# Reordering the opening of a transformer layer: value weight products and their loads moved into the loop, small loads on ScalarE's queue, compressed keys ahead of the first fold

## The chip, the cores and the metric

The kernel runs on all 8 cores of one Trainium2 chip. Each core computes one of eight sequences; nothing is exchanged. The metric is device time in microseconds of the slowest core, median of several runs.

## The reference

One layer in float32 per sequence `x` (256 tokens x 256): attention with compressed keys and values (16 heads, causal), residual and layer norm, then a gated feed-forward of 1024, residual and layer norm.

```python
q = (x @ Wq.T)                       # 16 heads x (128 without position + 64 rotary)
ckv = x @ Wkva.T                     # 64 compressed + 64 rotary key columns
kv = rms_norm(ckv[:, :64], weight) @ Wkvb.T      # per head: 128 key, 128 value
q_pe, k_pe = rotate(q_pe, cos, sin), rotate(ckv[:, 64:], cos, sin)
attn = softmax(causal(q_full @ k_full.T * 192 ** -0.5))
x = layernorm(x + (attn @ v) @ Wo.T)
x = layernorm(x + (silu(x @ w_gate.T) * (x @ w_up.T)) @ w_down.T)
```

## The kernel before

Weights are folded on TensorE: for each of the 8 head pairs `s`, `fold_a(s)` multiplies the query weights with the key half of `Wkvb`, and `fold_b(s)` the value half with `Wo`, so that attention works on the 128 compressed columns `ckv` alone. Products that need float32 accuracy are split in a high and a low part (`three`: three fast products); ScalarE makes the high parts, VectorE the low ones, GpSimd those of the rotary weights (`rope_parts`) and the normalisation of the probabilities. SyncE's queue loads `wa` (448 KB per pair, 4 buffers), `wb` (352 KB per pair, 3 buffers) and the feed-forward weights `wff` (512 KB, 3 buffers), in program order, a load waiting until its buffer is free. Every engine executes its own list in order. In the opening TensorE makes the `ckv` columns and their transpose `kt`, and the queries and scores of the first pairs; the loop over pairs then does transposes of the probabilities of pair s, scores of s+2, queries of s+3, `fold_a` of s+4, a `fold_b`, and the values of s. After it come the output projection and the feed-forward.

Of the kernel before, what the change touches and what calls it, by code (L numbers as in the profile page):

```python
# [21 lines left out]
P = 128  # L22
# [6 lines left out]
NP = NH // 2  # L29
NJ = FF // P  # L30
NL = 4
ND = 2
WF = 2 * 2 * NC * P
A_SLOTS, B_SLOTS, F_SLOTS = 4, 3, 3

B_PAIR = {0: 2, 2: 3, 4: 4, 5: 5, 6: 6, 7: 7}

PROJECTED = {NP - 2: [0, 1], NP - 1: [2]}
SCALE = float(DQ) ** -0.5
# [12 lines left out]
def layer(nc, x, xt_in, wkva, norm_w, cos_sin, wa, wb, wff, out):  # L52
    with ExitStack() as ctx:
# [15 lines left out]
        cs = sb("cs", [ROPE, 2])  # L69
# [132 lines left out]
        @block.sync  # L202
        def _(sp):
            def load_a(s):
                if s >= A_SLOTS:
                    sp.wait_ge(a_done, s - A_SLOTS + 1)
                    sp.wait_ge(pe_lo_ready, s - A_SLOTS + 1)
                sp.dma_start(wa_raw[:, s % A_SLOTS, :], wa[s]).then_inc(wa_loaded[s], 16)

            def load_b(s):  # L210
                if s >= B_SLOTS:
                    sp.wait_ge(b_done, s - B_SLOTS + 1)
                sp.dma_start(wb_raw[:, s % B_SLOTS, :], wb[s]).then_inc(wb_loaded[s], 16)

            def load_f(i):
                if i >= F_SLOTS:
                    sp.wait_ge(gu_lo_ready, 2 * (i - F_SLOTS + 1))
                sp.dma_start(ff_raw[:, i % F_SLOTS, :], wff[i]).then_inc(ff_loaded[i], 16)

            sp.dma_start(cs[:, :], cos_sin).then_inc(cs_loaded, 16)  # L220
            sp.dma_start(wkva_raw[:, :], wkva).then_inc(wkva_loaded, 16)
            load_a(0)
            sp.dma_start(xt[:, :, :], xt_in).then_inc(xt_loaded, 16)
            load_a(1)
            sp.dma_start(normw[:, :], norm_w.rearrange("(a n) -> a n", a=1).partition_broadcast(P))\
                .then_inc(normw_loaded, 16)
            load_a(2)
            load_b(0)
            load_a(3)
            load_b(1)  # L230
            load_a(4)
            load_f(0)
            load_a(5)
            load_b(2)
            load_a(6)
            load_b(3)
            load_f(1)
            load_a(7)
            sp.dma_start(x_res[:, :, :], x.rearrange("(t p) c -> p t c", p=P)).then_inc(x_loaded, 16)
            load_f(2)  # L240
            for s in range(B_SLOTS + 1, NP):
                load_b(s)
            for i in range(F_SLOTS, NL + ND):
                load_f(i)
            for t in range(NT):
                sp.wait_ge(y_ready, t + 1)
                sp.dma_start(out[t * P:(t + 1) * P, :], y[:, t, :]).then_inc(stored, 16)
            sp.wait_ge(stored, 16 * NT)

        @block.tensor  # L250
        def _(pe):
# [122 lines left out]
                last = nc.tensor.matmul(wkva_ps[:, c * P:(c + 1) * P], wkva_raw[:, c * P:(c + 1) * P], kfold[:, :],  # L374
                                        start=True, stop=True)
            last.then_inc(wkva_done, 1)
            fold_a(0)
            pe.wait_ge(wkvat_ready, 1)
            pe.wait_ge(xt_loaded, 16)
            for t in range(NT):  # L380
                for c in range(NC):
                    last = nc.tensor.matmul(ckv_ps[:, t * P:(t + 1) * P], xt[:, c, t * P:(t + 1) * P], wkvat[:, c, :],
                                            start=(c == 0), stop=(c == NC - 1))
            last.then_inc(ckv_done, 1)
            queries(0)
            fold_a(1)
            pe.wait_ge(c_ready, 1)
# [1 line left out]
            for t in range(NT):  # L389
                last = nc.tensor.transpose(kt_ps[:, t * P:(t + 1) * P], ckv[:, t, :], ident[:, :])  # L390
            last.then_inc(kt_done, 1)
            fold_b(0)
            fold_a(2)
            queries(1)
            pe.wait_ge(kt_lo_ready, 1)
            scores(0)
            fold_a(3)
            scores(1)
            queries(2)

            for s in range(NP):
                transposes(s)
                if s == 0:
                    fold_b(1)
                if s + 2 < NP:
                    scores(s + 2)
                if s + 3 < NP:
                    queries(s + 3)
                if s + 4 < NP:
                    fold_a(s + 4)  # L410
                if s in B_PAIR:
                    fold_b(B_PAIR[s])
                if s == NP - 3:
                    pe.wait_ge(q_lo_ready, NP)
                    pe.wait_ge(x_loaded, 16)
                    for t in range(NT):
                        residual(out_ps, x_res, t)
                if s in PROJECTED:
                    project(PROJECTED[s])
                values(s)  # L420
# [34 lines left out]
        def _(act):  # L455
# [3 lines left out]
            def fold_hi(s):  # L459
                act.wait_ge(a_done, s + 1)  # L460
                copy(a_fold(a_hi, s), fold_of_ps()).then_inc(a_hi_ready, 1)

            def q_parts(s):
                act.wait_ge(q_done, s + 1)
                copy(q0[:, s % 2, :, :], q_bank(s)[:, :, 0:P])
                copy(q1_hi[:, s % 2, :, :], q_bank(s)[:, :, P:S]).then_inc(q_act_ready, 1)
# [26 lines left out]
                copy(chunk_of(ff_hi, j), raw_of(j)).then_inc(gu_hi_ready, 1)  # L493


            act.wait_ge(xt_loaded, 16)
            copy(xt_hi[:, :, :], xt[:, :, :]).then_inc(xt_hi_ready, 1)
            fold_hi(0)
            act.wait_ge(ckv_done, 1)
            for t in range(NT):  # L500
                last = nc.scalar.activation(squares[:, t, :], ckv_ps[:, t * P:t * P + LORA], ACT.Square,
# [1 line left out]
            last.then_inc(ssq_ready, 1)  # L503
            copy(ckv[:, :, LORA:P], ckv_ps[:, 0:NT * P].rearrange("p (t d) -> p t d", t=NT)[:, :, LORA:P])\
                .then_inc(ckv_ready, 1)
            q_parts(0)
            fold_hi(1)
            act.wait_ge(kt_done, 1)
            copy(kt[:, :], kt_ps[:, 0:P])
            copy(kt_hi[:, :], kt_ps[:, 0:S]).then_inc(kt_hi_ready, 1)  # L510
            b_high(0)
            fold_hi(2)
            q_parts(1)
            for h in range(2):
                exps(0, h)
            fold_hi(3)
            exps(1, 0)
            q_parts(2)
            exps(1, 1)

            for s in range(NP):
                for h in range(2):
                    pt_high(s, h)
                if s >= 1:
                    o_low_half(s - 1)
                else:
                    b_high(1)
                if s < NP - 3:
                    gate_up_high(s)
                    for h in range(2):  # L530
                        exps(s + 2, h)
                    q_parts(s + 3)
                    if s + 4 < NP:
                        fold_hi(s + 4)
                    if s in B_PAIR:
                        b_high(B_PAIR[s])
                else:

                    if s + 2 < NP:
                        exps(s + 2, 0)  # L540
                    b_high(s)
                    if s + 2 < NP:
                        exps(s + 2, 1)
                    gate_up_high(s)
# [20 lines left out]
        def _(dve):  # L565
# [83 lines left out]
            nc.vector.tensor_copy(wkvat[:, :, :], wkva_ps[:, 0:NC * P]).then_inc(wkvat_ready, 1)  # L649
            dve.wait_ge(xt_hi_ready, 1)  # L650
            low(xt_lo[:, :, :], xt[:, :, :], xt_hi[:, :, :]).then_inc(xt_lo_ready, 1)
            fold_lo(0)
            dve.wait_ge(ssq_ready, 1)
            nc.vector.tensor_scalar(msq[:, :], ssq[:, :], 1.0 / LORA, RMS_EPS, ALU.mult, ALU.add).then_inc(msq_ready, 1)
            dve.wait_ge(normw_loaded, 16)
            dve.wait_ge(ckv_ready, 1)
            dve.wait_ge(rms_ready, 1)
# [5 lines left out]
            fold_lo(1)  # L663
            dve.wait_ge(kt_hi_ready, 1)
            low(kt_lo[:, :], kt_ps[:, 0:S], kt_hi[:, :]).then_inc(kt_lo_ready, 1)
            b_low(0)
            fold_lo(2)
            maxima(0, 0)
            q_low(1)
            maxima(0, 1)  # L670
            for h in range(2):
                row_reciprocals(0, h)
            for h in range(2):
                maxima(1, h)
            fold_lo(3)
            q_low(2)
            for h in range(2):
                row_reciprocals(1, h)

            for s in range(NP):  # L680
                pt_low(s, 0)
                if s < NP - 3:
                    maxima(s + 2, 0)
                    pt_low(s, 1)
                    maxima(s + 2, 1)
                    if s >= 1:
                        o_add(s - 1)
                    else:
                        b_low(1)
                    gate_up_low(s)  # L690
                    for h in range(2):
                        row_reciprocals(s + 2, h)
                    q_low(s + 3)
                    if s + 4 < NP:
                        fold_lo(s + 4)
                    if s in B_PAIR:
                        b_low(B_PAIR[s])
                else:
                    if s + 2 < NP:
                        maxima(s + 2, 0)  # L700
                        o_add(s - 1)
                        pt_low(s, 1)
                        maxima(s + 2, 1)
                        b_low(s)
                        for h in range(2):
                            row_reciprocals(s + 2, h)
                    else:
                        pt_low(s, 1)
                        o_add(s - 1)
                        b_low(s)  # L710
                    gate_up_low(s)
# [152 lines left out]
```

## Time and profile before

| | before |
|---|---|
| timed, median of 3 runs (lowest to highest) | 96.08 us (95.97 to 96.81) |
| profiled execution, span of the slowest core (2) | 93.6 us |
| spans of the 8 cores | 88.1 to 93.6 us |
| TensorE busy on core 2 | 83.0 us (89%) |
| VectorE, ScalarE, GpSimd busy | 58.6, 51.1, 46.1 us |
| loaded from memory | 10.39 MB |

The record gives the profiled execution only by its span, from the first to the last instruction of a core; the time of a run is taken outside and is longer. The page, cut to what matters (each digit is the busy share of a fortieth of the span, 2.34 us, in tenths; PEclk is the clock granted to TensorE, in tenths of full speed):

```profile
span 93.6 us, 1830 instructions; the slowest of 8 cores (88.1 to 93.6 us)
...
PE   4967932999999999999999999999989999999920
...
PEclk9999996558999999999999999999999999999999
DMA  0984299999918970001300096150000000000003
...
PE 73%; DMA 12%; DVE 4%; SPq 3%; issue 3%; POOL 1%; POOLq 1%
...
L332 PE MATMUL b_ps<-wb_raw 128*128 128x256 f32 x32 | 9.4, 419 | 2.4 <-DMA wb_raw<-wb_dram 2.4
...
wa_raw<-wa_dram SPq DMA_DIRECT2D x8, 448.0 KB, 8.3
...
wb_raw<-wb_dram SPq DMA_DIRECT2D x8, 352.0 KB, 6.6
...
normw<-norm_w_dram SPq DMA_DIRECT2D x1, 32.0 KB, 9.0
```

In the lines of groups, the figures behind the bar are total busy time in us, mean ns of one, and the idle time before them with what ended it. In the lines of transfers, the last number is the median us from issue to landing.

### The profile page before, as it was taken

What the parts mean: (1) busy time and instruction counts of PE and PEld (TensorE: products, weight loads), DVE (VectorE), ACT (ScalarE), POOL (GpSimd) and SP (SyncE); (2) the same over time, 40 slices, a digit from 0 to 9 for tenths busy, and PEclk for the clock granted to TensorE, in tenths of its full rate; (3) what the DMA queues carried; (4) which work ended last, traced back from release to release, by engine and by line L of the source; (5) the groups of instructions that cost most, each with busy time, mean ns of one, the idle gap of its engine ahead of it and who ended that gap; (6) DMA issues with size and microseconds to landing.
All of it is one profiled execution on the core that took longest, in us unless ns stands there. A gap on an engine that the chain in (4) does not pass through costs nothing.

```text
span 93.6 us, 1830 instructions; the slowest of 8 cores (88.1 to 93.6 us)
## 1 busy us (share of the span) xinstructions
PE 83.0 (89%) x601; PEld 78.1 (83%) x601; DVE 58.6 (63%) x199; ACT 51.1 (55%) x156; POOL 46.1 (49%) x89
## 2 busy tenths in 40 slices
PE   4967932999999999999999999999989999999920
PEld 4856912899989999999999898999976999999910
DVE  1224051113668879897889897899475389884360
ACT  5005340113899979997999987968103154561000
POOL 6113734000579571989858587663259993000220
PEclk9999996558999999999999999999999999999999
DMA  0984299999918970001300096150000000000003
GB/s 0 195 234 137 47 302 311 322 338 300 367 76 234 353 252 8 7 0 22 132 0 0 0 333 266 28 207 0 0 0 7 0 0 3 0 0 7 0 0 112
DMA packets 4249, 10.77 MB, mean 115 GB/s; under 512 B 656, under 2 KB 1296, under 8 KB 4240
## 3 DMA queue, kind: packets, MB, share of 16 engines
q1 hardware_dynamic: 4240, 10.65, 35.8%
q8 instruction: 5, 0.08, 0.4%
q14 instruction: 4, 0.03, 0.1%
HBM read 10.39 MB, written 0.26 MB: 114 GB/s over the span
## 4 chain that ended last, share of the span: by engine, by line
PE 73%; DMA 12%; DVE 4%; SPq 3%; issue 3%; POOL 1%; POOLq 1%
DMA wb_raw<-wb_dram 12%; PE b_ps L332 9%; PE a_ps L269 6%; PE t_ps L305 6%; PE o_ps L322 6%; PE s_ps L294 4%; PE q_ps L254 4%; PE q_ps L255 4%; PE q_ps L253 4%; PE s_ps L439 2%; PE t_ps L440 2%; PE s_ps L440 2%; PE s_ps L444 2%; PE t_ps L444 2%; PE s_ps L253 2%
## 5 line engine op out<-in xcount | busy, mean ns | idle before, releaser
L764 POOL TENSOR_SCALAR prob<-prob,rrow 128x128 f32<-128x128 f32 (+1 forms) x32 | 13.6, 443 | 11.1 <-DVE rrow L593 11.1
L472 ACT ACTIVATE prob<-prob,nmax 128x128 f32<-128x128 f32 (+1 forms) x32 | 14.2, 445 | 1.8 <-DVE nmax L586 1.8
L332 PE MATMUL b_ps<-wb_raw 128*128 128x256 f32 x32 | 9.4, 419 | 2.4 <-DMA wb_raw<-wb_dram 2.4
L586 DVE CUSTOM_DVE_ANT_0 prob<-s_ps,mask 128x128 f32<-128x128 f32 (+1 forms) x32 | 9.9, 351 | 2.3 <-PE s_ps L255 2.3
L569 DVE TENSOR_TENSOR pt_lo<-t_ps,pt_hi 128x384 fp32r<-128x384 f32 x16 | 8.7, 555 | 2.2 <-ACT pt_hi L457 1.9
L269 PEld LDWEIGHTS a_ps<-wa_raw 128*128 128x128 f32 x64 | 8.8, 210 | 1.3 <-DMA wa_raw<-wa_dram 1.1
L269 PE MATMUL a_ps<-wa_raw 128*128 128x64 f32 x64 | 8.9, 287 | 0.9 <-DMA wa_raw<-wa_dram 0.9
L777 POOL TENSOR_TENSOR rstd<-vareps,mhalf 128x1 f32<-128x1 f32 x4 | 2.2, 551 | 14.6 <-DVE vareps L627 14.6
L743 POOL TENSOR_SCALAR o_hi<-o_sum 128x256 fp32r<-128x256 f32 x7 | 4.8, 687 | 8.8 <-DVE o_sum L605 8.8
L332 PEld LDWEIGHTS b_ps<-wb_raw 128*128 128x128 f32 x32 | 6.0, 207 | 3.2 <-DMA wb_raw<-wb_dram 2.6
L253 PE MATMUL q_ps<-xt_hi,a_hi 128*128 128x256 f32 x28 | 8.0, 284 | 0.6 <-DVE xt_lo L569 0.6
L457 ACT ACTIVATE pt_hi<-t_ps 128x384 fp32r<-128x384 f32 x16 | 6.9, 486 | 2.5 <-PE t_ps L305 2.2
L255 PE MATMUL q_ps<-xt_hi,a_lo 128*128 128x256 f32 x28 | 7.9, 282 | 0.0
L254 PE MATMUL q_ps<-xt_lo,a_hi 128*128 128x256 f32 x28 | 7.9, 282 | 0.0
L305 PE MATMUL t_ps<-ident,prob 128*128 128x128 f32 x48 | 6.5, 272 | 0.0
L294 PE MATMUL s_ps<-kt,q 128*128 128x128 f32 x32 | 6.5, 284 | 0.0
L260 PE MATMUL t_ps<-warm 128*128 128x256 f32 x29 | 5.3, 342 | 1.2 <-DVE warm L635 1.2
L746 POOL TENSOR_TENSOR a_lo<-wa_raw,a_hi 128x256 fp32r<-128x256 f32 x8 | 5.9, 734 | 0.7
L746 POOL TENSOR_TENSOR o_lo<-o_sum,o_hi 128x256 fp32r<-128x256 f32 x7 | 5.8, 831 | 0.6
L472 ACT ACTIVATION_READ_ACCUMULATOR prob<-prob,nmax 128x1 f32 x32 | 6.0, 188 | 0.0
L253 PEld LDWEIGHTS q_ps<-xt_hi,a_hi 128*128 128x128 f32 x28 | 5.3, 190 | 0.7 <-DVE xt_lo L569 0.7
L260 PEld LDWEIGHTS t_ps<-warm 128*128 128x128 f32 x29 | 4.7, 242 | 1.4 <-DVE warm L635 1.2
(153 smaller groups left out, 262.9 us busy)
## 6 DMA issues: line engine op xcount, KB each, us to landing
wa_raw<-wa_dram SPq DMA_DIRECT2D x8, 448.0 KB, 8.3
ff_raw<-wff_dram SPq DMA_DIRECT2D x6, 512.0 KB, 6.0
wb_raw<-wb_dram SPq DMA_DIRECT2D x8, 352.0 KB, 6.6
xt<-xt_dram SPq DMA_DIRECT2D x1, 256.0 KB, 5.3
x_res<-x_dram SPq DMA_DIRECT2D x1, 256.0 KB, 3.8
out_dram<-y SPq DMA_DIRECT2D x2, 128.0 KB, 1.7
wkva_raw<-wkva_dram SPq DMA_DIRECT2D x1, 128.0 KB, 2.4
normw<-norm_w_dram SPq DMA_DIRECT2D x1, 32.0 KB, 9.0
```

The source lines that it names most:

```text
L253: nc.tensor.matmul(ps, w_hi, m_hi, start=start, stop=False)
L254: nc.tensor.matmul(ps, w_hi, m_lo, start=False, stop=False)
L255: return nc.tensor.matmul(ps, w_lo, m_hi, start=False, stop=stop)
L260: nc.tensor.matmul(ps[:, 0:S], warm[:, 0:P], warm[:, :], start=True, stop=True)
L269: last = nc.tensor.matmul(a_ps[:, at:at + LORA], wa_raw[:, s % A_SLOTS, h * HID + c * P:h * HID + (c + 1) * P], wa_raw[:, s % A_SLOTS, WA_ ...
L294: nc.tensor.matmul(s_ps[h][:, 0:P], q0[:, i, h, :], kt[:, :], start=True, stop=True)
L305: last = nc.tensor.transpose(t_ps[h][:, i * P:(i + 1) * P], prob[:, s % 2, h, i * P:(i + 1) * P], ident[:, :])
L332: last = nc.tensor.matmul(b_ps[:, 0:HID], wb_raw[:, s % B_SLOTS, h * LORA:h * LORA + P], wb_raw[:, s % B_SLOTS, WB_O + h * HID:WB_O + (h + ...
L472: last = nc.scalar.activation(prob[:, i, h, cols], prob[:, i, h, cols], ACT.Exp, bias=nmax[:, i, h, t:t + 1], scale=-1.0, accum_out=rowsum ...
L586: last = nc.vector.tensor_tensor_reduce(out=prob[:, i, h, cols], in0=s_ps[h][:, cols], in1=mask[:, (1 - t) * P:2 * P], scale=-SCALE, scala ...
L746: return nc.gpsimd.tensor_tensor(to, of, high.bitcast(F32), ALU.subtract)
L764: last = nc.gpsimd.tensor_scalar(prob[:, i, h, cols], prob[:, i, h, cols], rrow[:, i, h, t:t + 1], 1.0, ALU.mult, ALU.mult)
```

## The change

`fold_b(0)` and `fold_b(1)`, with their splits on ScalarE and VectorE, leave the opening: `fold_b(s)` now stands in turn s of the loop. Their loads follow later in the queue. The loads of `cs` and `normw` are issued by ScalarE. The `ckv` product stands ahead of `fold_a(0)`, followed by four filler products on zeros (`keep_busy`). `queries(1)` and `queries(2)` stand one place earlier, ahead of `fold_a(2)` and `scores(1)`, and the splits on ScalarE and VectorE follow the new order.

```diff
-B_PAIR = {0: 2, 2: 3, 4: 4, 5: 5, 6: 6, 7: 7}
@@ SyncE
-            sp.dma_start(cs[:, :], cos_sin).then_inc(cs_loaded, 16)
             sp.dma_start(wkva_raw[:, :], wkva).then_inc(wkva_loaded, 16)
-            load_a(0)
             sp.dma_start(xt[:, :, :], xt_in).then_inc(xt_loaded, 16)
-            load_a(1)
-            sp.dma_start(normw[:, :], ...partition_broadcast(P)).then_inc(normw_loaded, 16)
-            load_a(2)
+            for s in range(5):
+                load_a(s)
             load_b(0)
-            load_a(3)
-            load_b(1)
-            load_a(4)
             load_f(0)
             load_a(5)
+            load_b(1)
+            load_a(6)
             load_b(2)
-            load_a(6)
-            load_b(3)
             load_f(1)
             load_a(7)
+            load_b(3)
             sp.dma_start(x_res[:, :, :], ...).then_inc(x_loaded, 16)
             load_f(2)
-            for s in range(B_SLOTS + 1, NP):
-                load_b(s)
-            for i in range(F_SLOTS, NL + ND):
-                load_f(i)
+            load_b(4)
+            load_b(5)
+            load_f(3)
+            load_b(6)
+            load_b(7)
+            load_f(4)
+            load_f(5)
@@ TensorE
-            fold_a(0)
             ... ckv products ...
             last.then_inc(ckv_done, 1)
+            fold_a(0)
+            keep_busy(4, t_ps[0])
             queries(0)
             fold_a(1)
             ... transposes of ckv into kt_ps ...
-            fold_b(0)
+            queries(1)
             fold_a(2)
-            queries(1)
             pe.wait_ge(kt_lo_ready, 1)
             scores(0)
+            queries(2)
+            scores(1)
             fold_a(3)
-            scores(1)
-            queries(2)
             for s in range(NP):
                 transposes(s)
-                if s == 0:
-                    fold_b(1)
                 ...
-                if s in B_PAIR:
-                    fold_b(B_PAIR[s])
+                fold_b(s)
@@ ScalarE (VectorE alike, with low parts)
+            act.dma_start(cs[:, :], cos_sin).then_inc(cs_loaded, 16)
+            act.dma_start(normw[:, :], ...partition_broadcast(P)).then_inc(normw_loaded, 16)
             act.wait_ge(xt_loaded, 16)
             copy(xt_hi[:, :, :], xt[:, :, :]).then_inc(xt_hi_ready, 1)
-            fold_hi(0)
             ... squares, ckv ...
+            fold_hi(0)
             q_parts(0)
             fold_hi(1)
             ... kt, kt_hi ...
-            b_high(0)
+            q_parts(1)
             fold_hi(2)
-            q_parts(1)
             for h in range(2):
                 exps(0, h)
+            q_parts(2)
+            for h in range(2):
+                exps(1, h)
             fold_hi(3)
-            exps(1, 0)
-            q_parts(2)
-            exps(1, 1)
             ... in the loop: b_high(s) once in each turn
```

## Rows read from the trace of the kernel before

**Rows 1.** Core 2: timeline of TensorE (start, us, tile, idle before), then windows 15.7-21.7, 26.4-80.
```profile
15.70 2.07 PE L332 MATMUL b_ps<-wb_raw 128*128 128x256 f32 x4 [2.37 <-DMA wb_raw<-wb_dram]
...
26.38 0.82 PE L305 MATMUL t_ps<-ident,prob 128*128 128x128 f32 x6
...
15.70:21.70 6.00, 6.00 (x24) 5.64 (x25) 0.85 (x2) 0.77 (x2) 0.00 (x0) 0.51 1.01 324
...
26.40:80.00 53.60, 53.15 (x403) 50.17 (x402) 42.96 (x143) 39.34 (x120) 36.62 (x62) 1.00 0.25 82
```
**Rows 2.** Core 1: timeline of TensorE.
```profile
12.93 1.13 PE L332 MATMUL b_ps<-wb_raw 128*128 128x256 f32 x4 [0.80 <-DMA wb_raw<-wb_dram]
...
20.86 0.82 PE L305 MATMUL t_ps<-ident,prob 128*128 128x128 f32 x6
```
**Rows 3.** Cores: span and mean granted TensorE clock of each.
```profile
core 1: 88.2 us, clock 1.000
core 2: 93.6 us, clock 0.962
```

More of the change, by code:

```diff
@@ L218, in load_f @@
                 sp.dma_start(ff_raw[:, i % F_SLOTS, :], wff[i]).then_inc(ff_loaded[i], 16)
-            sp.dma_start(cs[:, :], cos_sin).then_inc(cs_loaded, 16)
             sp.dma_start(wkva_raw[:, :], wkva).then_inc(wkva_loaded, 16)
-            load_a(0)
             sp.dma_start(xt[:, :, :], xt_in).then_inc(xt_loaded, 16)
-            load_a(1)
-            sp.dma_start(normw[:, :], norm_w.rearrange("(a n) -> a n", a=1).partition_broadcast(P))\
-                .then_inc(normw_loaded, 16)
-            load_a(2)
+            for s in range(5):
+                load_a(s)
             load_b(0)
-            load_a(3)
-            load_b(1)
-            load_a(4)
             load_f(0)
             load_a(5)
+            load_b(1)
+            load_a(6)
             load_b(2)
-            load_a(6)
-            load_b(3)
             load_f(1)
             load_a(7)
+            load_b(3)
             sp.dma_start(x_res[:, :, :], x.rearrange("(t p) c -> p t c", p=P)).then_inc(x_loaded, 16)
             load_f(2)
-            for s in range(B_SLOTS + 1, NP):
-                load_b(s)
-            for i in range(F_SLOTS, NL + ND):
-                load_f(i)
+            load_b(4)
[5 more added lines that the diff above has]
+            load_f(5)
             for t in range(NT):
@@ L493, in gate_up_high @@
                 copy(chunk_of(ff_hi, j), raw_of(j)).then_inc(gu_hi_ready, 1)
+            act.dma_start(cs[:, :], cos_sin).then_inc(cs_loaded, 16)
+            act.dma_start(normw[:, :], norm_w.rearrange("(a n) -> a n", a=1).partition_broadcast(P))\
+                .then_inc(normw_loaded, 16)
             act.wait_ge(xt_loaded, 16)
             copy(xt_hi[:, :, :], xt[:, :, :]).then_inc(xt_hi_ready, 1)
-            fold_hi(0)
             act.wait_ge(ckv_done, 1)
@@ L525, in _ @@
                     o_low_half(s - 1)
-                else:
-                    b_high(1)
                 if s < NP - 3:
@@ L534, in _ @@
                         fold_hi(s + 4)
-                    if s in B_PAIR:
-                        b_high(B_PAIR[s])
+                    b_high(s)
                 else:
@@ L651, in _ @@
             low(xt_lo[:, :, :], xt[:, :, :], xt_hi[:, :, :]).then_inc(xt_lo_ready, 1)
-            fold_lo(0)
             dve.wait_ge(ssq_ready, 1)
             nc.vector.tensor_scalar(msq[:, :], ssq[:, :], 1.0 / LORA, RMS_EPS, ALU.mult, ALU.add).then_inc(msq_ready, 1)
+            fold_lo(0)
             dve.wait_ge(normw_loaded, 16)
@@ L665, in _ @@
             low(kt_lo[:, :], kt_ps[:, 0:S], kt_hi[:, :]).then_inc(kt_lo_ready, 1)
-            b_low(0)
+            q_low(1)
             fold_lo(2)
-            maxima(0, 0)
-            q_low(1)
-            maxima(0, 1)
+            for h in range(2):
+                maxima(0, h)
             for h in range(2):
                 row_reciprocals(0, h)
+            q_low(2)
             for h in range(2):
                 maxima(1, h)
-            fold_lo(3)
-            q_low(2)
             for h in range(2):
                 row_reciprocals(1, h)
+            fold_lo(3)
             for s in range(NP):
@@ L687, in _ @@
                         o_add(s - 1)
-                    else:
-                        b_low(1)
                     gate_up_low(s)
@@ L695, in _ @@
                         fold_lo(s + 4)
-                    if s in B_PAIR:
-                        b_low(B_PAIR[s])
+                    b_low(s)
                 else:
```

## The prediction

> TensorE bounds this kernel once its loop over head pairs has begun: on the slowest core it is busy 53.15 of the 53.6 us from 26.4 to 80 us. The opening decides when that loop starts. There the slowest core first stands 2.37 us until the first value weights land, because the product that reads them was placed ahead of everything else, and then runs at a granted clock of 0.51 (the lower level, 1.2 GHz) for 6 us; the loop's first transposes start at 26.38 us [rows 1]. A core of the same execution whose weights landed earlier waited 0.80 us, kept its clock at 1.000, began its loop at 20.86 us [rows 2] and ended at 88.2 us instead of 93.6 [rows 3].
>
> The change takes that product out of the opening, puts its load behind five key weight loads, and moves two small loads off the long queue. So TensorE should meet neither the 2.37 us wait nor the clock drop behind it. The slow cores should then begin their loops near 21 us, as the fast one did: 26.38 - 20.86 = 5.5 us earlier [rows 1, 2]. Not all is kept. The value product, 1.0 us for its pair at the full clock, only moves into the loop, where TensorE has no gaps; four filler products add about 0.5; the first key fold now waits for a load that is one place further back. I estimate 1.0 us given back: 93.6 - 5.5 + 1.0 = 89.1 us of span. The timed median stands 2.5 us over the slowest span (96.08 against 93.6), so 91.6.
>
> The fast cores gain next to nothing, perhaps lose half a microsecond; since the slowest core counts, that hardly matters.
>
> The strongest way to a slower result: loads still stall on some cores between 8 and 11 us, now with the first fold and all queries behind them and the small loads held up behind ScalarE's 1.28 us table load, so the clock falls over a longer stretch and the time is 97.5 us.
>
> Predicted: 91.6 us, range 89.8 to 94.6; chances 0.87 faster, 0.07 within 1%, 0.06 slower.

## The result, and the profile after

The changed kernel takes 97.52 us (median of 4 runs, 96.94 to 97.80), the kernel before 96.09 (4 runs, 95.97 to 96.81): a ratio of 1.0132, 95% interval 1.0077 to 1.0186. It is slower by about 1.3%, where 91.6 us had been forecast. The kernel before spreads more than this: in 19 further runs beside the experiments it took 94.27 to 97.84 us (median 95.98), in 7 on another chip 94.77 to 96.88 (median 96.37). The profiled execution of the changed kernel took 97.76 us; the span of its slowest core, now core 7, is 96.0 us, so a run's time stands 1.8 us over the slowest span. That holds for every run with both figures, of either kernel (1.75 to 1.91 us). One run of one kernel below (105.1 us, granted clock 0.84 to 0.86 on cores 0 to 3) fell in a slower state of the chip and is left out.

The page after:

```profile
span 96.0 us, 1838 instructions; the slowest of 8 cores (91.9 to 96.0 us)
...
PE   5898299889996999999999999999998999999920
...
PEclk9999999999999999999999999999999999999999
DMA  2716968959945076310905065060000000000003
...
wa_raw<-wa_dram SPq DMA_DIRECT2D x8, 448.0 KB, 7.3
...
wb_raw<-wb_dram SPq DMA_DIRECT2D x8, 352.0 KB, 3.7
...
normw<-norm_w_dram ACTq DMA_DIRECT2D x1, 32.0 KB, 8.3
```

The wait for the value weights is gone from the list of groups, and `wb` lands 3.7 us after its issue instead of 6.6. Yet the fastest core went from 88.1 to 91.9 us too: what was lost, all cores lost. Note the PEclk line, which is all nines: it is not to be believed for the opening, as the matmuls' own durations show next.

TensorE on core 7 after (start, duration, line and tiles, count, idle before and what ended it):

```profile
4.33 0.79 PE L364 MATMUL o_ps<-rope 64*128 64x128 f32 x2 [0.43 <-DVE rope L635]
...
7.63 2.08 PE L376 MATMUL t_ps<-wkvat,xt 128*128 128x128 f32 x8 [0.52 <-DVE wkvat L640]
11.60 1.97 PE L264 MATMUL a_ps<-wa_raw 128*128 128x64 f32 x8 [1.89 <-DMA wa_raw<-wa_dram]
14.54 0.55 PE L248 MATMUL q_ps<-xt_hi,a_hi 128*128 128x256 f32 x1
14.90 0.41 PE L249 MATMUL q_ps<-xt_lo,a_hi 128*128 128x256 f32 x1
15.11 0.41 PE L250 MATMUL q_ps<-xt_hi,a_lo 128*128 128x256 f32 x1
...
19.48 0.35 PE L248 MATMUL o_ps<-xt_hi,a_hi 128*128 128x256 f32 x1 [0.76 <-issue]
...
19.91 0.28 PE L248 MATMUL o_ps<-xt_hi,a_hi 128*128 128x256 f32 x1
20.03 0.28 PE L249 MATMUL o_ps<-xt_lo,a_hi 128*128 128x256 f32 x1
...
26.61 0.83 PE L300 MATMUL t_ps<-ident,prob 128*128 128x128 f32 x6
...
29.74 0.36 PE L248 MATMUL q_ps<-xt_hi,a_hi 128*128 128x256 f32 x1 [1.14 <-DVE a_lo L560]
```

The same product, 128x256, follows its neighbour after 0.21 us at 15 us and after 0.12 us at 20 us: up to 17.8 us this core ran at the lower clock (1.2 GHz). The record of the clock first has an entry at its rise, so a core that starts low is shown as full speed. The ckv products took 2.08 us, and the first fold began at 11.60 us and took 1.97. The answers to the same lines before, on the slowest core there (core 2):

```profile
7.80 1.13 PE L382 MATMUL t_ps<-wkvat,xt 128*128 128x128 f32 x8
9.48 0.36 PE L253 MATMUL q_ps<-xt_hi,a_hi 128*128 128x256 f32 x1 [0.55 <-DVE xt_lo L569]
```

So queries began at 9.48 us and now begin at 14.54. The loop's first transposes begin at 26.61 us against 26.38 [rows 1], after which the span takes 69.4 us more (96.0 - 26.61) against 67.2 (93.6 - 26.38). Two losses are thus to be explained: an opening that gained nothing from the wait it lost (queries 5.1 us later, and 12.1 us from there to the loop instead of 16.9), and 2.2 us behind it.

The transfers show the larger part of the first. Windows of one us on core 7 after (the last three columns: clock, DMA share, GB/s):

```profile
4.00:5.00 1.00, 0.68 (x2) 0.49 (x2) 0.38 (x2) 0.00 (x0) 0.00 (x0) 1.00 0.40 73
5.00:6.00 1.00, 1.00 (x5) 0.96 (x5) 0.23 (x1) 0.00 (x0) 0.00 (x0) 1.00 0.19 34
6.00:7.00 1.00, 1.00 (x6) 0.82 (x4) 0.00 (x0) 0.63 (x1) 0.00 (x0) 1.00 0.10 40
7.00:8.00 1.00, 0.48 (x2) 0.37 (x2) 0.84 (x2) 0.00 (x0) 0.00 (x0) 1.00 0.33 80
8.00:9.00 1.00, 1.00 (x6) 1.00 (x6) 0.18 (x1) 0.00 (x0) 0.00 (x0) 1.00 0.62 102
9.00:10.00 1.00, 0.71 (x4) 0.41 (x2) 0.00 (x0) 0.25 (x3) 0.00 (x0) 1.00 0.97 334
```

And on core 2 before:

```profile
7.00:8.00 1.00, 0.92 (x9) 0.82 (x9) 0.00 (x0) 0.32 (x1) 0.79 (x2) 1.00 0.94 284
8.00:9.00 1.00, 0.93 (x8) 0.73 (x7) 0.65 (x2) 0.63 (x3) 0.00 (x0) 1.00 0.12 43
9.00:10.00 1.00, 0.52 (x4) 0.55 (x5) 0.54 (x3) 0.65 (x5) 0.24 (x1) 1.00 0.03 9
10.00:11.00 1.00, 1.00 (x11) 1.00 (x10) 0.00 (x0) 0.00 (x0) 0.92 (x3) 1.00 0.04 12
11.00:12.00 1.00, 0.99 (x10) 0.85 (x8) 0.00 (x0) 0.66 (x2) 0.69 (x1) 1.00 0.68 168
```

There is the same hole in both, 3 to 5 us long. Before it stood at 8 to 11 us on four of the eight cores (21 to 74 GB/s from 8 to 11 us on cores 0, 2, 4, 7; 283 to 330 on the others). After it stands at 4 to 7 us on all eight (44 to 148 GB/s against 189 to 264 before in the same stretch). In the records of the single packets it coincides with the load of `normw`, 128 packets that all read the same 256 bytes: they pass between 7.4 and 12.0 us on the cores that had the hole before, in 1.3 to 3.0 us on the others, and from about 3.3 to between 7.2 and 10.4 us on all cores after.

### The profile page after: what moved, and what is told of

Read it like the earlier page. It is cut to its first block, busy times and chain, and to the rows that moved or that the text cites. A ratio compares the mean times of both kernels' runs of the same rounds, so it can differ in the third digit from the quotient of the medians.

```text
span 96.0 us, 1838 instructions; the slowest of 8 cores (91.9 to 96.0 us)
## 1 busy us (share of the span) xinstructions
PE 85.4 (89%) x605; PEld 80.4 (84%) x605; DVE 58.7 (61%) x199; ACT 51.0 (53%) x156; POOL 45.9 (48%) x89
## 4 chain that ended last, share of the span: by engine, by line
PE 69%; DMA 10%; DVE 6%; ACT 5%; issue 4%; POOL 1%; SPq 1%; POOLq 1%
DMA wa_raw<-wa_dram 10%; PE a_ps L264 8%; PE b_ps L327 7%; PE o_ps L317 5%; PE q_ps L248 5%; PE t_ps L300 5%; PE q_ps L249 4%; PE q_ps L250 4%; ACT prob L464 4%; PE s_ps L289 2%; PE s_ps L431 2%; PE t_ps L431 2%; PE t_ps L436 2%; PE s_ps L436 2%; PE t_ps L432 2%
## 5 line engine op out<-in xcount | busy, mean ns | idle before, releaser
L464 ACT ACTIVATE prob<-prob,nmax 128x128 f32<-128x128 f32 (+1 forms) x32 | 14.1, 444 | 3.1 <-DVE nmax L577 3.0
L248 PE MATMUL q_ps<-xt_hi,a_hi 128*128 128x256 f32 x28 | 8.7, 311 | 1.2 <-DVE a_lo L560 1.1
L327 PE MATMUL b_ps<-wb_raw 128*128 128x256 f32 x32 | 8.4, 386 | 0.0
L249 PE MATMUL q_ps<-xt_lo,a_hi 128*128 128x256 f32 x28 | 8.4, 301 | 0.0
L250 PE MATMUL q_ps<-xt_hi,a_lo 128*128 128x256 f32 x28 | 8.4, 301 | 0.0
L255 PE MATMUL t_ps<-warm 128*128 128x256 f32 x33 | 7.0, 373 | 1.2 <-DVE warm L626 1.2
L730 POOL TENSOR_SCALAR a_hi<-wa_raw 128x256 fp32r<-128x256 f32 x8 | 3.2, 405 | 9.0 <-DMA wa_raw<-wa_dram 9.0
L248 PEld LDWEIGHTS q_ps<-xt_hi,a_hi 128*128 128x128 f32 x28 | 5.8, 208 | 1.7 <-issue 1.6
L255 PEld LDWEIGHTS t_ps<-warm 128*128 128x128 f32 x33 | 6.1, 269 | 1.4 <-DVE warm L626 1.2
```

Of the source, the lines that this page charges most:

```text
L248: nc.tensor.matmul(ps, w_hi, m_hi, start=start, stop=False)
L249: nc.tensor.matmul(ps, w_hi, m_lo, start=False, stop=False)
L250: return nc.tensor.matmul(ps, w_lo, m_hi, start=False, stop=stop)
L255: nc.tensor.matmul(ps[:, 0:S], warm[:, 0:P], warm[:, :], start=True, stop=True)
L327: last = nc.tensor.matmul(b_ps[:, 0:HID], wb_raw[:, s % B_SLOTS, h * LORA:h * LORA + P], wb_raw[:, s % B_SLOTS, WB_O + h * HID:WB_O + (h + ...
L464: last = nc.scalar.activation(prob[:, i, h, cols], prob[:, i, h, cols], ACT.Exp, bias=nmax[:, i, h, t:t + 1], scale=-1.0, accum_out=rowsum ...
```

## The experiments

Three theories. A: the early load of `normw` opens the hole ahead of everything the opening needs, and `cs`, 0.9 us later on ScalarE's queue, delays the first products; so the weights are late and the clock stays low, and the time goes up. B: the order on TensorE, ckv ahead of the first fold, makes the gaps, and the small loads are incidental. C: apart from both, the loop got a new wait, the 1.14 us at 29.74 us above.

### Small loads put back in the changed kernel

```diff
+            sp.dma_start(cs[:, :], cos_sin).then_inc(cs_loaded, 16)
             sp.dma_start(wkva_raw[:, :], wkva).then_inc(wkva_loaded, 16)
             sp.dma_start(xt[:, :, :], xt_in).then_inc(xt_loaded, 16)
-            for s in range(5):
+            for s in range(2):
                 load_a(s)
+            sp.dma_start(normw[:, :], ...).then_inc(normw_loaded, 16)
+            for s in range(2, 5):
+                load_a(s)
@@ ScalarE
-            act.dma_start(cs[:, :], cos_sin)...
-            act.dma_start(normw[:, :], ...)...
```

> The changed kernel with one part undone: the loads of cs and normw are issued by SyncE again, cs first and normw behind the second key weight load. Theory A (the early broadcast of normw holds up all transfers from 4 to 7 us and more, and cs comes about 1 us later, so the first key weights land at 8.2 to 11.6 us and TensorE keeps the lower clock until 11 to 18 us): the first fold starts near 8 us, the clock rises near 5 to 6 us, the loop starts near 21 us on most cores, and the time is 92 to 93.5 us. Theory B (the order on TensorE, the ckv products ahead of the first fold, is what leaves the gaps and the low clock; the small loads are incidental): the low clock stays in the opening and the time stays within 1 us of 97.5.

Measured: 94.85 us (94.59 to 94.87), 0.9835 of the kernel before (0.9799 to 0.9871). That is 2.7 us less than with the whole change, so B as stated falls; but it is 1.4 us above the top of the range that A gave (92 to 93.5). Its timeline of TensorE shows why. On core 7, the slowest, and on core 4:

```profile
3.82 0.79 PE L369 MATMUL o_ps<-rope 64*128 64x128 f32 x2
...
7.13 2.08 PE L381 MATMUL t_ps<-wkvat,xt 128*128 128x128 f32 x8 [0.52 <-DVE wkvat L642]
...
23.42 0.83 PE L305 MATMUL t_ps<-ident,prob 128*128 128x128 f32 x6
```

```profile
6.88 1.16 PE L381 MATMUL t_ps<-wkvat,xt 128*128 128x128 f32 x8 [0.52 <-DVE wkvat L642]
...
20.49 0.83 PE L305 MATMUL t_ps<-ident,prob 128*128 128x128 f32 x6
```

Five cores had the full clock at the ckv products (1.16 us) and began the loop at 20.5 to 21.8 us, three had not (2.08 us) and began it at 23.1 to 23.4. The slowest core counts. The lower clock can thus last without the small loads in front; in the whole change it lasted on all eight cores.

### Small loads moved alone, in the kernel before

```diff
@@ SyncE
-            sp.dma_start(cs[:, :], cos_sin).then_inc(cs_loaded, 16)
-            sp.dma_start(normw[:, :], ...).then_inc(normw_loaded, 16)
@@ ScalarE
+            act.dma_start(cs[:, :], cos_sin).then_inc(cs_loaded, 16)
+            act.dma_start(normw[:, :], ...).then_inc(normw_loaded, 16)
             act.wait_ge(xt_loaded, 16)
```

> The kernel before with one part of the change alone: cs and normw are issued by ScalarE at its start, nothing else moved. Theory A: transfers fall to a trickle between 4 and 7 us here too, the first fold starts at 8.5 us or later on every core instead of 6.5 to 7.7, the clock rises late, and the time is 98 to 100 us. Theory B: within 1 us of 96.1.

Measured: 93.62 us (93.32 to 94.07), 0.9729 of before (0.9672 to 0.9786): faster by 2.7%, the opposite of what A expected. Its slowest core (5) shows both sides of the move:

```profile
7.41 1.10 PE L266 MATMUL a_ps<-wa_raw 128*128 128x64 f32 x8 [1.25 <-DMA wa_raw<-wa_dram]
10.12 2.05 PE L379 MATMUL t_ps<-wkvat,xt 128*128 128x128 f32 x8 [1.61 <-DMA xt<-xt_dram]
15.95 0.39 PE L387 MATMUL t_ps<-ident,ckv 128*128 128x128 f32 x2
24.18 0.82 PE L302 MATMUL t_ps<-ident,prob 128*128 128x128 f32 x6
```

The hole stands early (its core 5 moved 46 GB/s from 5 to 6 us) and delays `xt`, as A says. But from 7 us on the transfers of that core run at 288 to 370 GB/s, and no core waits for the value weights any more: the 2.37 us wait [rows 1] is gone without touching the product that waited, and the loop starts at 20.9 to 24.2 us instead of 20.7 to 26.4. That is so although all eight cores ran the ckv products at the lower clock (2.02 to 2.05 us). So each part of the change may be a gain that the other one also brings.

### norm_w as 128 rows in memory

```diff
-            act.dma_start(normw[:, :], norm_w.rearrange("(a n) -> a n", a=1).partition_broadcast(P))
+            act.dma_start(normw[:, :], norm_w)
@@ inputs
-    "norm_w": np.asarray(L0_attn_kv_a_norm_weight)
+    "norm_w": np.broadcast_to(np.asarray(L0_attn_kv_a_norm_weight), (P, LORA))
```

> The changed kernel, but norm_w lies in memory as 128 equal rows, so the load of normw is no longer 128 reads of the same 256 bytes; the queue, the place and the 128 packets of 256 bytes are as in the change. If it is the reading of one address by all partitions that stops the other transfers, the rate stays near 250 to 300 GB/s from 4 to 7 us, the first key weights land by 8 us and the time is 93 to 95 us. If small packets as such, or the second queue, stop them, the trickle stays and the time is 97 to 98 us. Theory B expects 97 to 98 us too.

Measured: 96.38 us (95.77 to 96.78, 10 runs), 1.0043 of before (0.9999 to 1.0086). The traffic does what the first case says: same queue, place and packets, but distinct addresses, and `normw` lands 4.5 to 5.7 us after its issue instead of 6.4 to 9.5. On its slowest core:

```profile
4.79 0.79 PE L364 MATMUL o_ps<-rope 64*128 64x128 f32 x2 [0.90 <-DVE rope L635]
...
12.76 0.55 PE L248 MATMUL q_ps<-xt_hi,a_hi 128*128 128x256 f32 x1
```

```profile
4.00:5.00 1.00, 0.21 (x1) 0.21 (x2) 0.63 (x3) 0.40 (x1) 0.00 (x0) 1.00 1.10 284
5.00:6.00 1.00, 1.00 (x4) 0.78 (x5) 0.23 (x1) 0.23 (x1) 0.00 (x0) 1.00 0.86 228
6.00:7.00 1.00, 1.00 (x7) 1.00 (x7) 0.00 (x0) 0.00 (x0) 0.00 (x0) 1.00 0.94 309
```

The hole is gone on all cores (189 to 274 GB/s from 4 to 7 us), so it is the reading of one address by all partitions that all but stops the other transfers, not the small packets or the second queue. The time fell by 1.1 us only, not by the 2.5 to 4.5 expected: `cs` still came late, TensorE waited 0.90 us for it here, and six of eight cores kept the low clock until 10.9 us or longer. The two cores that did not (1 and 5) ended at 89.4 and 89.5 us, the other six at 91.9 to 94.7. The late `cs` explains most of what is left to the kernel with both small loads put back (96.38 against 94.85 us): on the slowest core of each, the rotation product starts at 4.79 against 3.82 us and the queries at 12.76 against 11.79, both 0.97 us later, and the clock rises at 16.4 against 14.1, so the loop starts 1.6 us later. `cs` was not moved alone; this share is read from the rows.

### The split of the fourth fold one place earlier

```diff
@@ ScalarE
-            for h in range(2):
-                exps(1, h)
+            exps(1, 0)
             fold_hi(3)
+            exps(1, 1)
@@ VectorE
-            for h in range(2):
-                row_reciprocals(1, h)
+            row_reciprocals(1, 0)
             fold_lo(3)
+            row_reciprocals(1, 1)
```

> The changed kernel with the split of the fourth key fold one place earlier on ScalarE and VectorE (between the two exponentials of pair 1, and between its two reciprocals). Theory C (beside the opening, the change has put a wait of 1.1 us in the first turn of the loop, where TensorE's queries of pair 3 wait for that split): the wait falls to 0.3 us or less and the time falls by 0.5 to 1.0 us, to about 96.7. If another wait takes its place, for the probabilities, the time stays within 0.3 us of 97.5.

Measured: 96.77 us (96.37 to 97.02, 10 runs), 1.0151 of before (1.0097 to 1.0204), 0.75 us less than with the whole change. The wait is 0.36 us instead of 1.14, as C says:

```profile
28.58 0.36 PE L248 MATMUL q_ps<-xt_hi,a_hi 128*128 128x256 f32 x1 [0.36 <-DVE a_lo L560]
```

### The order of the opening undone, and the later part alone

With A short of its number and the two gains perhaps the same one, two more kernels complete the table. In the first, the first key weights load ahead of `xt` and the first fold and its splits stand ahead of the ckv products; the small loads stay on ScalarE's queue.

```diff
             sp.dma_start(wkva_raw[:, :], wkva).then_inc(wkva_loaded, 16)
+            load_a(0)
             sp.dma_start(xt[:, :, :], xt_in).then_inc(xt_loaded, 16)
-            for s in range(5):
+            for s in range(1, 5):
                 load_a(s)
@@ TensorE
             last.then_inc(wkva_done, 1)
+            fold_a(0)
             ... ckv products ...
-            fold_a(0)
             keep_busy(4, t_ps[0])
```

> The changed kernel with its opening order undone: the first key weights load ahead of xt and the first fold and its split stand ahead of the ckv products again; cs and normw stay on ScalarE's queue, and the fillers and all that follows stay as changed. Theory A' (each part alone helps, but together the late transfers meet an order in which the first fold, its two splits and the queries stand in a row behind the last of them): the queries of pair 0 start at 10 to 12.6 us, as with the small loads moved alone, instead of 12 to 14.5, the loop starts 1.5 to 2 us earlier, and the time is 95 to 96 us. Theory A'' (late transfers alone, whatever the order): 97 to 98 us.

Measured: 96.19 us (median of 3 runs, 95.82 to 96.41; kernel before beside it 94.77 to 96.88, median 96.37). That is 1.3 us less than with the whole change, a little above the range that A' gave. The queries of its slowest core (1) began at 13.84 us and its loop at 25.02 us. About 1 us of that is the four fillers, which A' did not price:

```profile
11.14 2.05 PE L378 MATMUL t_ps<-wkvat,xt 128*128 128x128 f32 x8 [1.95 <-DMA xt<-xt_dram]
12.84 1.20 PE L256 MATMUL t_ps<-warm 128*128 128x256 f32 x4
```

From the ckv products to the queries it took 2.70 us here, and 1.70 on the slowest core with the small loads moved alone (10.12 to 11.82), which has no fillers; the splits that the queries need were ready at 12.7 us. In the whole change the split of the first fold was ready only at 14.44 us and the fillers ended at 14.54: there they filled a wait.

The second is the kernel before with the later part alone: small loads, first fold and opening loads as before, no fillers; `fold_b(s)` in turn s, its loads and the new order of queries, scores and splits as changed.

```diff
@@ against the changed kernel: the edits of the kernel just above and of
@@ the one with the small loads put back, and
-            keep_busy(4, t_ps[0])
             queries(0)
```

> The kernel before with the later part of the change alone: the value products and their loads moved into the loop, with the new order of queries, scores and splits from the transposes of ckv on; small loads, first fold and fillers as before. If the value load at the front of TensorE's list was what delayed the loop on the slow cores, no core waits for it, the loop starts at 20.5 to 23 us on every core, and with the 69.4 us from the loop's start to the end that the changed kernel takes (67.2 before) the time is 93 to 94.5 us. If the transfers' stall at 8 to 11 us or the clock delays the loop as before without it, the time is 97 to 98 us.

Measured: 94.38 us (94.19 to 94.76; kernel before beside it 94.77 to 96.88, median 96.37). All four runs lie below all seven of the kernel before, if only just; by medians that is 2%, against its shortest runs 0.4 us. No core waits for value weights, the loop starts at 19.6 to 23.1 us, and the span from there is 69.3 us on the slowest core. So the forecast's wait goes away when its part is made alone. That core (6) still shows the new wait:

```profile
26.19 0.36 PE L253 MATMUL q_ps<-xt_hi,a_hi 128*128 128x256 f32 x1 [1.15 <-DVE a_lo L561]
```

Its clock shows what one execution is worth. TensorE's list up to the first queries is that of the kernel before. Core 3 stood idle 1.27 us ahead of its first fold here, as core 3 of the kernel before did:

```profile
7.89 1.97 PE L269 MATMUL a_ps<-wa_raw 128*128 128x64 f32 x8 [1.27 <-DMA wa_raw<-wa_dram]
```

```profile
7.68 1.10 PE L269 MATMUL a_ps<-wa_raw 128*128 128x64 f32 x8 [1.27 <-DMA wa_raw<-wa_dram]
```

The one has the full clock from 13.7 us on, the other from 6.0.

All together, from the slowest core's timeline in each profiled execution, us (the first three kernels have no fillers ahead of the queries, the others four):

| kernel | first fold | queries | loop starts | from there | span | median |
|---|---|---|---|---|---|---|
| before | 6.62 | 9.48 | 26.38 | 67.2 | 93.6 | 96.1 |
| small loads alone | 7.41 | 11.82 | 24.18 | 67.3 | 91.5 | 93.6 |
| later part alone | 7.67 | 11.11 | 23.06 | 69.3 | 92.4 | 94.4 |
| both, opening order as before | 7.22 | 13.84 | 25.02 | 69.4 | 94.4 | 96.2 |
| later part and opening order, no small loads | 9.00 | 11.79 | 23.42 | 69.7 | 93.1 | 94.9 |
| the whole change | 11.60 | 14.54 | 26.61 | 69.4 | 96.0 | 97.5 |

## Why the prediction was wrong

The forecast was 91.6 us, and 97.52 was measured, 1.3% slower than before. It expected the slowest core to start its loop over head pairs 5.5 us earlier; it started 0.2 us later, at 26.61 us instead of 26.38. The main cause: the loads of `normw` (the same 256 bytes read by 128 partitions) and of `cs` were moved to the front. With these two alone put back, the changed kernel took 94.85 us instead of 97.5. On the slowest core the first queries began 5.1 us later (14.54 us instead of 9.48), 2.7 of it by the small loads (11.79 with them put back) and the rest by the new order and the lower clock. That used up the 4.8 us gained between the queries and the loop, where the 2.4 us wait for the first value weights and the low clock behind it are gone. Another 2.2 us were added behind the loop's start.

**The value product at the front delays the slow cores: right.** With the product and its loads moved and the opening otherwise left as it was, the kernel took 94.4 us beside 96.4 for the kernel before (seven runs, 94.8 to 96.9), and no core waited for value weights.

**Moving the small loads costs nothing: wrong, and this step failed first.** The forecast said only that they leave the long queue. `normw` passes while all other transfers nearly stop. Before, that hole lay at 8 to 11 us on four cores; after, at 4 to 7 us on all eight, in front of `xt` and the first key weights, and the first fold of the slowest core began at 11.60 us instead of 6.62. With `norm_w` laid out as 128 rows the hole was gone (284, 228 and 309 GB/s from 4 to 7 us on that kernel's slowest core, against 73, 34 and 40 on the changed kernel's) and the time 1.1 us lower. `cs` landed 2.2 to 3.4 us after its issue instead of 1.9 to 2.0, and TensorE now waited 0.43 us for what is made of it. The remaining 1.5 us of the 2.7 go mostly with this: between the kernel with 128 rows and the one with both loads put back, the slowest core's rotation product and queries differ by 0.97 us each and its loop start by 1.6. The hole was visible before: 9 to 43 GB/s at 8 to 11 us on the slowest core, with `normw` landing 9.0 us after its issue. It was not tied to its cause.

**The clock drop is avoided: wrong.** The fall at about 15 us is gone, but the start now runs on at the lower clock until 11 to 18 us on all cores, where before it had risen by 4.6 to 6.4. On core 7 the ckv products cost 2.08 us instead of 1.13 on the slowest core before, the first fold 1.97 instead of 1.10, and the twelve products of the first queries 2.70 (14.54 to 17.24) instead of 1.51 (9.48 to 10.99): 3.0 us more for the same work. What TensorE did ahead of it: it stood idle 0.43 us before the rotation product, 0.52 before the ckv products and 1.89 before the first fold. The Trainium skill, "TensorE: Matmul & The Clock Gate", section "Part 1: The HAM clock gate (the "warmup" mystery)", says that "the default state is throttled, and activity releases the throttle"; the trace agrees, each core of the changed kernel starting low and rising once ahead of the loop. Why it rose late is not settled. Two cores of the kernel with 128 rows had the 0.52 us gap and full clock from 4.7 and 4.8 us, others with the same gap had not. And with the value product moved alone, small loads and first products as before, core 3 had the same 1.27 us gap ahead of its first fold as core 3 of the kernel before, and the full clock from 13.7 us instead of 6.0. With the small loads put back, three cores of eight still ran low until 13.4 to 14.1 us. So the small loads' move is not the only thing that decides it.

**1.0 us given back: mis-sized, it was 2.2.** From the loop's start to the end the changed kernel takes 69.4 us, the kernel before 67.2. The extra value product in the loop is 0.9 of it (one product: that of pair 1 already stood in the loop's first turn, only that of pair 0 left the opening). The rest is mostly a wait of 1.14 us which the forecast did not look for: the split of the fourth fold had been put behind both exponentials of pair 1 on ScalarE and both reciprocals on VectorE, and TensorE's queries of pair 3 need it. Moved one place forward, the wait fell to 0.36 us and the time by 0.75 us. A second new wait eats what the opening gained by losing its value product: the queries of pair 1, now one place earlier, stand 0.76 us until VectorE has made the low part of the second fold (done at 19.37 us; they start at 19.48). The kernel before filled that time with the value product. The four fillers, priced at 0.5 us, cost next to nothing in the change, where they fill a wait for the first fold's split.

**The gains do not add, and the costs do.** Moving the small loads alone made the kernel before 2.7% faster (93.6 us), moving the value products alone about 2% by medians (94.4 us). Both end the same wait, the one by having the hole pass earlier, the other by not needing the weights. Together (opening order as before, with the four fillers) they took 96.2 us. The rows account for it from the 93.6 us: 2.1 us more from the loop's start to the end (69.4 against 67.3) and 1.0 us of fillers, which in this order fill no wait, make 96.7. The ckv products ahead of the first fold, with the fillers, cost 0.5 us without the small loads' move (94.4 to 94.85). With it the order costs 1.3 us (96.2 to 97.5), fillers in both; as they cost 1.0 us in the one order and next to nothing in the other, about 2 us without them, an estimate. In the new order the first fold, its two splits and the queries stand in a row behind the last load, where before the splits ran beside the ckv products.

**The step from span to time: off by 0.7 us, the other way.** The forecast added 2.5 us, the median of 96.08 less a profiled span of 93.6. That span was not of a median run: wherever a run's time and spans are both on record, they differ by 1.75 to 1.91 us. Even with the small loads put back the kernel stayed 3.3 us above the forecast: the slowest core's loop started 2.5 us later than at 20.9 us, because it ran low until 14.1 us, the part behind it took 1.5 us more than the 68.2 forecast, and this step takes 0.7 off.

The sentence on the slower side had named this outcome with its time, 97.5 us (late loads, with the first fold and all queries behind them), and gave it a chance of 0.06. Its route was partly wrong: the stall came at 4 to 7 us and not at 8 to 11, and ScalarE issued the small loads at 0.74 and 1.31 us, ahead of its table load at 1.92, so that load did not hold them up. That its number is met to 0.1 us is luck.

## What to carry to other kernels

Before a small load is moved, look at what the rate of all transfers does while it passes, core by core; a load that broadcasts one short row to all partitions can all but stop the others for microseconds (34 to 73 GB/s from 4 to 7 us on the slowest core here), and it should pass where nothing urgent is behind it, or be laid out as distinct rows. When a change joins several moves, ask of each pair whether they remove the same wait: if so, one gain is to be counted, and all the costs. And price an opening with its first products at the lower clock, on the slowest core: here they took 2.08 instead of 1.13 us and 1.97 instead of 1.10, with the small loads put back some cores had the full clock from 5 us and others of the same execution from 14, and two cores with the same gaps went either way.

## What the runs showed of the hardware

- 128 packets of 256 bytes from one address held the transfers of a core to 44 to 148 GB/s for 3 us (4 to 7 us, all cores of the changed kernel); the same packets from 128 rows left them at 189 to 274 GB/s. In the kernel before, four cores of the same execution had the hole and four had not, which stays unexplained.
- A second queue did not set the broadcast apart from the rest: issued by ScalarE it stopped the transfers that SyncE had issued. The Trainium skill, "DMA: Bandwidth & Descriptors", section "Issuing engines are not separate DMA queues", says that transfers issued by different engines "will ultimately run on the same 16 DMA engines and interleave with each other"; the trace agrees.
- The record of the granted clock can show full speed where a core is at the lower level from its start (core 7 after: 1.00 throughout, with 0.21 us between the starts of its 128x256 products at 15 us and 0.12 at 20 us). Durations decide.
